# A static order of four interleaved streams, planned with one set of priorities or with a set for each stretch

## The diff under test

The planner alone is changed. Each step's key has a priority for each kind and engine instead of each kind, an optional one for an attention, and all priorities can be overridden in each of 38 stretches of 100 us of planned time. A TensorE step's planned length is doubled while the model holds the clock at half, which it decides from the planned activity. A few planned durations differ (`spread`, `scores`, `turn`). A stream's head start (`PHASES`) is apart from its progress. Steps, their instructions, the waits in front of them and the buffers are as before; what is issued is the same in another order, with other PSUM banks.

```diff
     if kind == "spread":
-        return [(G, 0.08 + 0.00178 * 4 * keys)]
+        return [(G, 0.18 + 0.00185 * 4 * keys)]
...
-        return [(P, 0.3 + (0.00182 if tiles == 4 else 0.00182) * 4 * keys + mask)]
+        return [(P, 0.2 + 0.00175 * 4 * keys + mask)]
...
-        return [(P, 0.44), (A, 0.48)]
+        return [(P, 0.47), (A, 0.48)]
...
+def attention_of(step):
+
+    return None if step[0] in BY_STREAM + ("stats", "apply", "norm") else step[1]
+
+
+def priorities(stretch):
+
+    change = CHANGES[stretch] if CHANGES else {}
+    eager = {(kind, engine): v for table in (EAGER, change) for kind, by in table.items() if isinstance(by, dict)
+             for engine, v in by.items()}
+    ahead = {**AHEAD, **{a: v for a, v in change.items() if isinstance(a, int)}}
+    return change.get("LEAD", LEAD), change.get("STAY", STAY), eager, ahead
...
+    def at_clock(t, length):
+
+        pass_windows(t)
+        begin = t
+        while length > 1e-9:
+            rate = 0.5 if half[0] else 1.0
...
+        return t - begin
...
-        key = t + LEAD * work[n][m] - EAGER.get(step[0], 0.0) + (STAY if switch else 0.0)
+        key = (t + lead * (work[n][m] + PHASES[n]) - eager.get((step[0], engine), 0.0) - ahead.get(attention_of(step), 0.0)
+               + (stay if switch else 0.0))
...
+        if t >= (stretch + 1) * STRETCH and stretch + 1 < len(CHANGES):
+            stretch += 1
+            lead, stay, eager, ahead = priorities(stretch)
+            continue
         chain = parts(step)
         k = [e for e, _ in chain].index(engine)
-        end = t + chain[k][1] + (SWITCH if switch else 0.0)
+        length = at_clock(t, chain[k][1]) if engine == P else chain[k][1]
+        end = t + length + (SWITCH if switch else 0.0)
...
-LEAD = 0.416394515
-PHASES = (0, 0.280901424, 0.477195298, 0.528231786)
-STAY = 47.9352789
-EAGER = {"load": 1.5, "stats": -0.3, "apply": -0.2, "bias": -4, "spread": 2.7, "scores": 0.3,
...
+LEAD = 0.843250387
+PHASES = (0, 0.0401438836, 0.51722497, 0.559567675)
+STAY = 38.3004681
+EAGER = {"stats": {V: -0.6, G: -1.5}, "apply": {A: -0.6}, "values": {P: 0.9}, "spread": {G: 13}, "soft": {V: 0.4},
...
+AHEAD = {}
+STRETCH = 100
+CHANGES = [
+    {"mix": {A: 0.8}, "conv": {V: 1.3}},
+    {"LEAD": 0.431875414, "mix": {A: 0.8}, "conv": {V: 1.3}, "mamba_out": {P: -10.6}},
+    {"LEAD": 0.456716382, "turn_out": {A: 6.2}, "hidden": {P: 5.7, A: -2}, "gate_norm": {V: 1.4}},
...
+    {"LEAD": 2.64103008, "scores": {P: 2.5}, "out": {P: -1.7}, "mlp": {V: 2.6}, "down": {V: -0.4}, "pairs": {V: 2.4}},
+]
```

More of the change, by code:

```diff
@@ L267, in parts @@
     }[kind]
+ENGINES = (P, V, A, G, Y)
+WINDOW, DROP, RISE = 3.413, 0.4, 0.85
 LATE = {P: 0.16, V: 0.0, A: 0.11, G: 0.0, Y: 0.0}
@@ L410, in timetable @@
     for n, steps in enumerate(streams):
-        done, spent = [], PHASES[n]
+        done, spent = [], 0.0
         for step in steps:
-            done.append(spent)
-            spent += dict(parts(step)).get(P, 0.0) / total
+            done.append(spent / total)
+            spent += dict(parts(step)).get(P, 0.0)
         work.append(done)
@@ L423, in timetable, with pass_windows @@
     known = {}
+    half, window, active = [True], [0], [0.0]
+    def pass_windows(t):
+        while (window[0] + 1) * WINDOW <= t:
+            share = active[0] / WINDOW
+            half[0] = share < RISE if half[0] else share < DROP
+            active[0] = 0.0
+            window[0] += 1
+    def at_clock(t, length):
[3 more added lines that the diff above has]
+            rate = 0.5 if half[0] else 1.0
+            d = min(length / rate, (window[0] + 1) * WINDOW - t)
+            active[0] += d
+            length -= d * rate
+            t += d
+            if length > 1e-9:
+                pass_windows(t + 1e-9)
+        return t - begin
     def ready(n, engine, m):
@@ L472, in cost @@
                 beside = sum(free_now[b - 1] + free_now[b + 1] for b in o)
-                return max(clear + HOP, t), beside, -sum(bank_free[b] for b in o)
+                return max(clear + HOP, t), beside, -sum(bank_free[b] for b in sorted(o))
             option = min(banks_of(step), key=cost)
@@ L478, in candidate @@
         switch = engine == A and step[0] in TABLE and table[0] != TABLE[step[0]]
-        key = t + LEAD * work[n][m] - EAGER.get(step[0], 0.0) + (STAY if switch else 0.0)
+        key = (t + lead * (work[n][m] + PHASES[n]) - eager.get((step[0], engine), 0.0) - ahead.get(attention_of(step), 0.0)
+               + (stay if switch else 0.0))
         return key, n, engine, m, step, t, option, switch
+    stretch = 0
+    lead, stay, eager, ahead = priorities(stretch)
     while True:
@@ L489, in timetable @@
                 best[c[2]] = c
-        _, n, engine, m, step, t, option, switch = min(best.values(), key=lambda c: c[5])
+        _, n, engine, m, step, t, option, switch = min(best.values(), key=lambda c: (c[5], ENGINES.index(c[2])))
+        if t >= (stretch + 1) * STRETCH and stretch + 1 < len(CHANGES):
+            stretch += 1
+            lead, stay, eager, ahead = priorities(stretch)
+            continue
         chain = parts(step)
         k = [e for e, _ in chain].index(engine)
-        end = t + chain[k][1] + (SWITCH if switch else 0.0)
+        length = at_clock(t, chain[k][1]) if engine == P else chain[k][1]
+        end = t + length + (SWITCH if switch else 0.0)
         if engine == A and step[0] in TABLE:
@@ L519 @@
 FOREVER = 1e9
-LEAD = 0.416394515
-PHASES = (0, 0.280901424, 0.477195298, 0.528231786)
-STAY = 47.9352789
-EAGER = {"load": 1.5, "stats": -0.3, "apply": -0.2, "bias": -4, "spread": 2.7, "scores": 0.3,
-         "bias_mlp": -0.2, "hidden": 0.4, "context": 4.1, "fetch": -4.6, "down": -0.1, "step_size": 16.4,
-         "step_size2": -8.8, "decay_in": -1.8, "decay": 2.6, "weigh": 3.8, "gate_stats": -0.2,
-         "gate_norm": -10.3, "mamba_out": -0.3, "final": -3.9, "store": -3.7}
+LEAD = 0.843250387
@@ new lines @@
+PHASES = (0, 0.0401438836, 0.51722497, 0.559567675)
+STAY = 38.3004681
+EAGER = {"stats": {V: -0.6, G: -1.5}, "apply": {A: -0.6}, "values": {P: 0.9}, "spread": {G: 13}, "soft": {V: 0.4},
+         "mix": {P: -0.2, A: 0.1}, "regroup": {P: -0.3, V: 0.9}, "turn_out": {A: 6.3}, "out": {P: -0.2, V: 0.4},
+         "bias_mlp": {G: -5.8}, "hidden": {P: 7.7}, "mlp": {P: 2.1, V: 0.6}, "project": {P: -0.3, A: 0.6},
+         "context": {Y: -4}, "fetch": {Y: 2.3}, "route": {P: -0.1, A: 2.3}, "gates": {P: 0.3, V: 14.4, A: 3.5},
+         "expert_bias": {P: 2.6, V: 3.3}, "down": {P: -0.4}, "step_size": {V: -0.4}, "step_size2": {V: -33.6},
+         "conv": {P: 5.9, V: -0.1, A: -1.4}, "decay_in": {G: -3}, "decay": {A: 0.4}, "pairs": {V: 3.6},
+         "z": {P: 1.3, A: 1.3}, "weigh": {G: 6.8}, "rows": {V: 18.8}, "scan": {V: -6.3, G: 1.1},
+         "gate_stats": {V: 0.5}, "mamba_out": {P: -11.2, V: -2}, "final": {A: -1}, "store": {G: 7.2, Y: 3.7}}
@@ new lines @@
+AHEAD = {}
[4 more added lines that the diff above has]
+    {"LEAD": 0.456716382, "turn_out": {A: 6.2}, "hidden": {P: 5.7, A: -2}, "gate_norm": {V: 1.4}},
+    {"LEAD": 0.456716382, "turn_out": {A: 6.2}, "hidden": {P: 10.8, A: 3.1}, "z": {P: 5.5, A: 5.5},
+     "gate_norm": {V: 1.4}},
+    {"LEAD": 0.456716382, "turn_out": {A: 6.2}, "hidden": {P: 10.8, A: 3.1}, "z": {P: 5.5, A: 5.5},
+     "gate_norm": {V: 1.4}},
+    {"LEAD": 0.456716382, "turn_out": {A: 6.2}, "hidden": {P: 9.6, A: 1.9}, "expert_bias": {P: -0.5, V: 0.2},
+     "z": {P: 5.5, A: 5.5}, "gate_norm": {V: 1.4}},
+    {"STAY": 20.4199363, 2: -3.3, "scores": {P: -0.1}, "z": {P: 2.9}},
+    {"LEAD": 2.56456106, "STAY": 38.304686, "bias": {G: 3.5}, "decay": {A: 3.6}},
+    {"LEAD": 2.56456106, "STAY": 25.748728, "load": {Y: -1.1}, "bias": {G: 3.5}, "decay_in": {G: -2.4},
+     "decay": {A: 3.6}},
+    {"LEAD": 0.673321972, "STAY": 47.8475799, "load": {Y: -1.1}, "bias": {G: 3.5}, "decay_in": {G: -2.4},
+     "decay": {A: 3.6}},
+    {"LEAD": 0.975280285, "STAY": 59.8284097},
+    {"LEAD": 0.975280285, "STAY": 59.8284097, "norm": {P: 0.5}, "bias_mlp": {G: -9.1}},
+    {"step_size": {V: 0.5}},
+    {"out": {P: -0.3, V: 0.3}, "step_size": {V: 0.5}},
+    {"STAY": 46.6348883, "out": {P: -0.3, V: 0.3}, "gates": {P: -6.4, V: 7.7, A: -3.2}, "step_size": {V: 0.5},
+     "gate_stats": {V: -1.1, G: -1.6}},
+    {"LEAD": 2.00933657},
+    {"apply": {A: -4.7}, "rope": {P: 0.8, V: 0.8}, "regroup": {P: 0.2, V: 1.4}},
+    {1: 0.1, "load": {V: 0.3, Y: 0.3}},
+    {"LEAD": 0.579149187, "STAY": 34.4256498, 1: 0.1, "load": {V: 0.3, Y: 0.3}},
+    {"LEAD": 0.579149187, "STAY": 31.6316092, 1: 0.1, "load": {V: 0.3, Y: 0.3}, "bias": {G: 3.3}, "gates": {V: 13.9},
+     "expert_bias": {P: 0.6, V: 1.3}, "z": {P: 5.1, A: 5.1}, "final": {A: -0.2}},
+    {"LEAD": 0.579149187, "STAY": 31.6316092, 1: 0.1, "load": {V: 0.3, Y: 0.3}, "bias": {G: 3.3}, "gates": {V: 13.9},
+     "expert_bias": {P: -2.8, V: -2.1}, "decay": {P: -0.3}, "z": {P: 5.1, A: 5.1}, "mamba_out": {P: -8},
+     "final": {A: -0.2}},
```

(27 more changed lines are left out.)

## The program it belongs to

```python
def _attn(q, k, v, causal):                      # 16 heads of 8 (L2: 8 heads of 16)
    s = jnp.einsum('blhd,bmhd->bhlm', q, k)      # masks: causal, none, keys, pairs
    p = jax.nn.softmax(s, axis=-1)
    return jnp.einsum('bhlm,bmhd->blhd', p, v)

# L0: x += self attention (rope, causal); x += cross attention (rope); x += gelu(ln(x) W1) W2
# L1: x += self attention; x += cross attention; x += top-2 of 8 experts, softmax gates
# L2: x += mamba2(rms(x)): convolution, scan over 128 steps, gate; x += cross attention
# L3: x = ln(x + cross attention with a mask for each pair)
x = _L0_xattn_ref(x, ctx_1024, ...)
x = _L1_xattn_ref(x, ctx_1024, ...)
x = _L2_xattn_ref(x, ctx_1024, mask_1xS2_bf0, ...)
x = _L3_xattn_ref(x, ctx_1024, ctx_1024, mask_BxSxS2_ik1, ...)
```

## Baseline

| | |
|---|---|
| median of three runs | 4009.04 us (4006.03 to 4014.59) |
| the profiled execution, its own time | 4011.71 us |
| its span in the profile | 4009.9 us |
| busy: TensorE, its weight load | 3694.3 us, 2565.6 us |
| busy: VectorE, ScalarE, GpSimd | 2703.0 us, 2773.7 us, 879.0 us |
| mean granted TensorE clock | 0.978 |

### Its profile

The page is one execution under the profiler, slowest core; times in us unless marked ns, Lnnn a source line. Parts: engine busy times, 40 slices in busy tenths (PEclk is TensorE's granted clock), DMA queues, the critical chain, the costliest instruction groups (busy, mean ns, idle before and its releaser), DMA issues.

```text
span 4009.9 us, 86936 instructions
## 1 busy us (share of the span) xinstructions
PE 3694.3 (92%) x32576; PEld 2565.6 (64%) x32576; DVE 2703.0 (67%) x5916; ACT 2773.7 (69%) x4904; POOL 879.0 (22%) x996
## 2 busy tenths in 40 slices
PE   6889999998899989999989998999998989899997
PEld 3556766766566656667656665667765656666665
DVE  8776566575876675756776767565687777666464
ACT  4777767666676767765767776776576777777555
POOL 2121122122212121212321212121232212212121
PEclk9999999999999999999999998999999999999998
DMA  1000010100001000010000100001000000010100
GB/s 63 2 3 24 24 45 22 52 22 10 24 10 31 24 1 26 22 51 22 2 32 10 32 23 3 24 22 51 22 3 31 20 22 22 13 34 12 56 4 6
DMA packets 52615, 92.56 MB, mean 23 GB/s; under 512 B 11816, under 2 KB 35312, under 8 KB 51952
## 3 DMA queue, kind: packets, MB, share of 16 engines
q1 hardware_dynamic: 52208, 87.01, 6.6%
HBM read 82.80 MB, written 4.19 MB: 22 GB/s over the span
## 4 chain that ended last, share of the span: by engine, by line
PE 67%; DVE 19%; ACT 7%; issue 3%; POOL 2%; DMA 1%; SPq 0%; DVEq 0%; ACTq 0%; POOLq 0%
PE ps L991 12%; PE ps L1068 11%; PE ps L1060 10%; PE ps L1003 7%; PE ps L981 5%; DVE pr L1377 5%; DVE mx L1371 5%; PE ps L950 3%; PE ps L1011 3%; PE ps L976 2%; PE ps L1023 2%; ACT pt L1216 2%; PE ps L1035 1%; PE ps L1117 1%; PE ps L959 1%
## 5 line engine op out<-in xcount | busy, mean ns | idle before, releaser
L1371 DVE TENSOR_REDUCE mx<-ps 128x8 f32<-128x616 f32 (+1 forms) x704 | 671.5, 954 | 314.6 <-PE ps L981 296.0
L1216 ACT ACTIVATE pt<-ps 77x512 f32<-77x512 f32 (+1 forms) x1408 | 769.2, 593 | 145.8 <-PE ps L991 143.5
L991 PE MATMUL ps<-k_sb,pr 128*77 128x128 f32 (+1 forms) x5632 | 801.7, 283 | 53.7 <-DVE pr L1377 24.6
L1207 ACT ACTIVATE pr<-pr 128x616 f32<-128x616 f32 (+1 forms) x704 | 588.0, 839 | 333.7 <-DVE pr L1377 331.5
L991 PEld LDWEIGHTS ps<-k_sb,pr 128*77 128x77 f32 (+1 forms) x5632 | 631.5, 147 | 245.2 <-issue 122.0
L1377 DVE TENSOR_TENSOR pr<-ps,mx 128x616 f32<-128x616 f32 (+1 forms) x704 | 671.4, 954 | 74.6 <-PE ps L991 51.3
L1529 POOL TENSOR_TENSOR rstd<-var,k_sb 128x4 f32<-128x4 f32 (+1 forms) x160 | 162.9, 1018 | 1951.2 <-DVE var L1331 1733.9
L1060 PE MATMUL ps<-hT,ew 128*128 128x512 f32 x1024 | 492.6, 610 | 7.9 <-DMA ew<-weights 4.7
L1003 PE MATMUL ps<-pt,v 77*16 77x128 f32 (+2 forms) x11264 | 443.3, 279 | 43.5 <-ACT pt L1216 18.7
L1003 PEld LDWEIGHTS ps<-pt,v 77*16 77x16 f32 (+2 forms) x11264 | 252.5, 98 | 247.2 <-issue 110.1
L1225 ACT ACTIVATE og<-ps 128x256 f32<-128x256 f32 x704 | 264.3, 378 | 201.5 <-PE ps L1003 199.1
(11 more groups left out here) (169 smaller groups left out, 4966.1 us busy)
## 6 DMA issues: line engine op xcount, KB each, us to landing
ew<-weights SPq DMA_DIRECT2D x128, 512.0 KB, 4.7
x<-x SPq DMA_DIRECT2D x16, 256.0 KB, 3.1
out<-xh SPq DMA_DIRECT2D x16, 256.0 KB, 2.4
cT<-ctx_cols SPq DMA_DIRECT2D x16, 154.0 KB, 3.2
qT<-mask_pairs SPq DMA_DIRECT2D x16, 154.0 KB, 3.8
kx<-ctx_rows SPq DMA_DIRECT2D x16, 154.0 KB
w_sb<-weights SPq DMA_DIRECT2D x1, 1542.0 KB, 10.7
w_sb<-weights SPq DMA_DIRECT2D x1, 1280.0 KB
```

The source lines that it names most:

```text
L991: i = tr(p[0:keys, j * L:(j + 1) * L], pr[s][:, pl.slot(unit, 2), c:c + keys], ident)
L1207: go_act(v, v, ACT.Exp, scale=t.scale).then_inc(probs_ready.sem, 1)
L1216: go_act(pt[s][0:keys, q % 2, :], p[0:keys, :], ACT.Copy).then_inc(probsT_ready.sem, 1)
L1371: link(v_.tensor_reduce(m, tile, AX.X, ALU.max, negate=True))
```

## Forecast, written ahead of the run

TensorE was taken to bound the kernel, busy for 3694.3 of 4009.9 us. A fifth of some 365 us of idle time and half clock, about 73 us, was to go: 4009 - 73 = 3936 us, between 3870 and 4005.

## Measured

New time over old: 0.9575, so faster.

The changed kernel takes 3838.47 us (3835.85 to 3841.45), the kernel before 4007.54 us in the same comparison: a ratio of 0.9575, with a 95% interval of 0.9558 to 0.9592. It is 4.2% faster, 169 us.

The account below looks back on a forecast made before the run.

Parts of the forecast that it names:

- the pool: Whole kernel: TensorE's idle time between filling and draining, 276 us, plus up to 88 us from half clock; some 365 us.
- Start and end: First 25 us and last 30 us: 22.1 and 17.1 us of TensorE idle time, which an order hardly shortens.
- One premise: Whole kernel: the change adds and removes no instruction; only each engine's order and the PSUM banks differ.
- a fifth of the pool, about 73 us: Whole kernel: gain expected from planning each stretch by itself with the half clock counted, 4009 to 3936 us.
- the best stretch isn't a target for all: Three 300 us stretches from 1600 to 2500 us: full-clock work of 289, 263 and 259 us, with differing work mixes.
- the clock's part: Whole kernel: mean granted clock 0.978, taken as 4.4% of the span at half clock, worth up to 88 us.
- The way to the other side: A quarter of the kernel runs 4% below the mean through misplaced waits: about 4050 us; chance of slower 0.13.
- The rival of the table loads: ScalarE, from the experiments, not the prediction: 59 fewer activation-table loads (247 to 188) made the gain; no chance given.

## Afterwards

### Why the prediction was right in direction and wrong in size

The change reorders the same instructions of four interleaved streams. It made the kernel 169 us faster, from 4007.5 to 3838.5 us; the forecast was 3936 us, with 3870 as its lower bound.

**The main cause: a better order, planned with many more priorities, in which TensorE waits less for its next step.** TensorE's idle time fell from 315.6 to 199.4 us, 116.2 of the 175.8 us by which the profiled span is shorter; the other 59.6 us are the same matmuls run at a higher mean clock, 0.994 instead of 0.978. The planner before, given a newly searched table of priorities by stretch and the change's rule for ties (which engine's step is taken first when two start at the same planned time), took 3890.7 us, and with that rule and its general priorities searched anew it took 3911.6 us: 117 and 95 of the 169 us, without any count of the half clock. Eight orders, played through one common set of planned durations (those of the changed planner, with its half clock), rank on the chip as they rank in the plan, and each takes 65 to 95 us more than planned. For two of them, the second kernel just named and the changed one with only the first 19 stretches of its table, the time was forecast from the plan at 3908 and 3898 us; they took 3911.6 and 3899.0.

**Right: TensorE bounds the kernel, and the pool is idle time and half clock.** The forecast put that pool at 276 us of idle time between start and end and up to 88 us of clock, 365 us in all. Nearly all that was won came from it: 116.2 us of idle time and 59.6 of busy time. Start and end were rightly left out: in the first 25 us TensorE is busy for 3.79 us where it was 2.86, and in the last 30 us for 14.35 where it was 12.93. One premise was not exact: the forecast had no instruction added or removed, and there are 61 fewer, 59 of them loads of ScalarE's activation table.

**Wrong: the share of it, "a fifth of the pool, about 73 us".** It was 175.8 / 365, nearly a half. No row gave the fifth. The forecast's own rows gave a larger size: TensorE did 289 us of full-clock work in the best stretch of 300 us and 270 in the mean of three, so the whole kernel at the best stretch's rate would save an estimated 4009.9 x (1 - 270 / 289) = 264 us, and two thirds of that came. It was set aside by reading the difference between stretches as a difference in the mix of work: from 1600 to 1900 us TensorE was busy for 291.6 us, from 1900 to 2200 only for 268.1, and "the best stretch isn't a target for all". After the change those two stretches and the one from 2200 to 2500 stand at 290.8, 289.9 and 287.2 us, all at clock 1.00 after rounding. Other work lies in them now, but no mix of it holds TensorE down: between 400 and 3700 us the least busy 100 us hold 92.1 us of its work, where it was 82.3. The poor stretches were poorly ordered. The sign of it was in the waits: they were many and short, 24.6 us in 36 times with 1.5 us as the longest, on a VectorE that was busy for 67% of the span. Such short waits for an engine that has room are what the new order removed: all of TensorE's waits for VectorE fell from 128.7 to 47.5 us. Its waits for ScalarE, busy for 69% of the span, fell only from 147.7 to 125.2, so not every wait of this kind went.

**Also too low: the clock's part.** The fifth allowed it some 18 of its 88 us; it gave 59.6 us of TensorE time. Most of it came with fewer waits and without the account: in the kernel with the newly searched table of stretches, whose planner counts no half clock, busy time had already fallen by 44.3 us to 3650.0. How the two hang together is seen in the kernel before, in 10 us slices (us, busy us by engine, granted clock):

```profile
2260.00:2270.00 10.00, 7.20 (x86) 4.60 (x85) 8.38 (x21) 7.46 (x16) 2.50 (x3) 1.00 0.01 2
2270.00:2280.00 10.00, 9.74 (x96) 6.07 (x95) 8.32 (x10) 5.96 (x11) 4.49 (x4) 1.00 0.01 2
...
2450.00:2460.00 10.00, 10.00 (x88) 6.58 (x87) 5.41 (x13) 7.96 (x14) 7.56 (x7) 1.00 0.01 2
2460.00:2470.00 10.00, 5.68 (x40) 3.44 (x37) 9.69 (x14) 5.64 (x7) 0.00 (x0) 0.93 0.00 1
2470.00:2480.00 10.00, 10.00 (x65) 9.22 (x66) 6.49 (x9) 3.73 (x6) 1.22 (x1) 0.50 0.01 2
```

From 2450 on TensorE works without a pause, then for 5.68 of 10 us while VectorE is busy for 9.69, and the next slice is granted 0.50: 65 matmuls fill it, where 88 (of other shapes in part) filled the first. Here a few microseconds of waiting are paid a second time. Not every pause is: from 2260 on TensorE worked for 7.20 of 10 us, and the clock stayed at 1.00. The Trainium skill says in "TensorE: Matmul & The Clock Gate", section "What's actually happening", that throttled is the default state and that activity releases it. The trace agrees where TensorE stops: 0.50 stands behind the slice of 5.68 us, and from 4000 us on, when no matmul runs any more. At the start the granted clock seems not to fit, at 1.00 for the first 25 us with TensorE nearly idle; but TensorE's first two pairs of 128x512 matmuls take 2.05 and 1.92 us where a pair takes 1.02 from 28.25 us on, which half clock would explain and the recorded 1.00 doesn't.

**The way to the other side was small.** The forecast's slower case was that fitted priorities place waits where the chip doesn't have them, at about 4050 us. By the common planned durations the changed order took 84 us more than its plan and the order before 71: the chip strayed from the plan by 13 us more, and the plan was 182 us shorter. A slower kernel did come out of the same priorities, but in another way. With all of them kept and only the half clock not counted in the plan, it took 4101.8 us; with three planned durations set back by about 0.1 us, 4074.3 us, one run each. Both are slower than before the change, and their plans were long already, 4014 and 4009 us by the common durations. These priorities give a short plan only in the planner that they come with.

**The rival of the table loads falls.** The change has 59 fewer loads of ScalarE's activation table, 76 us of that engine. But among the eight orders the one of 202 loads took 4101.8 us and the one of 232 took 3890.7. ScalarE is busy for 71% of the span after the change, and the time doesn't follow the count of its loads; that they brought a small part isn't excluded. The Trainium skill, "ScalarE: Activation LUTs", section "What ACT_TABLE_LOAD costs", gives about 1283 ns for the load, which the trace shows to the nanosecond, and some 1380 ns of draining on top, by which 59 loads would be worth an estimated 157 us. The rows show no such drain: 1.6 us of idle time in all ahead of 89 loads before and 1.1 ahead of 64 after, and in the kernel before ScalarE's next instruction starts 0.01 us behind a load in the median of 246 (one load runs from 1608.80 to 1610.08 us, and the next instruction starts at 1610.09).

**What stays open.** The kernel with the newly searched table of stretches and the tie rule ends 52 us above the changed kernel. The two differ in durations, in general priorities, in the account of the half clock and in how long was searched, and no run parts these. TensorE's busy time differs by 3650.0 - 3634.7 = 15.3 us; that bounds what the account could bring through the clock itself. Whether it also helped to find an order with less idle time was not settled. Taking it out of the changed planner doesn't answer it, since that spoils the whole plan. The tie rule was not run alone: in the planner before it would shorten the plan from 3936 to 3893 us by the common durations, so some 43 of the 117 and of the 95 us may be its own. And each order comes with PSUM banks of its own, which no run parts from it.

### What to carry to other kernels

Where many short waits on engines with room make up the idle time of the bounding engine, don't put a poor stretch down to its mix of work without a row that shows it: here the best stretch as the mark for all would have promised 264 us, and 176 came. Count the half clock as part of the same pool: here most of it went when the waits went.
A static order that a planner makes is a draw from many: compare orders by the planned end under one set of durations, and expect the chip to follow (here 65 to 95 us later, over a range of 260 us; orders planned 20 us apart overlapped on the chip). Even the rule for ties draws another order.
Fitted priorities may be worth nothing in an altered planner (here two alterations made the kernel slower than before): search again after each change of the model, and don't measure one term's worth by taking it out of a fitted planner.

### What the runs showed of the hardware that was not expected

Of the hardware little was unexpected: the planner's ends, sums of fixed durations, rank eight orders of 87,000 instructions as the chip does, and the clock came back as the waits went, with no count of it in the plan (0.988 with the table of stretches searched for the planner before, 0.987 with its general priorities searched anew, against 0.978). Unexpected was how much the order is worth: the same instructions, but for up to 59 table loads, took between 3838 and 4102 us. So was that a load of the activation table costs ScalarE little more than its 1.283 us where the next instruction is ready: the median gap ahead of one is 0.02 us and behind one 0.01.
